# Decoder layer (linear attention, wkv, routed feed-forward): row blocks stored once and gathered from the result, wkv at other places

## The chip, the cores and the metric

The kernel runs on one core of a Trainium2 chip. The metric is the time of one execution on the device in microseconds (us). A core has five engines with programs of their own: TensorE (PE: matmuls, transposes; PEld: its weight loads), VectorE (DVE), ScalarE (ACT), GpSimd (POOL) and SyncE (SP), which only issues transfers. Each runs its program in order and waits for the others on semaphores. Transfers (DMAs) are issued by SP, ACT and POOL, each on a queue of its own, and are carried out by 16 shared DMA engines.

## The reference, cut to what matters

Four batches of 1024 tokens of 1024 channels, all float32.

```
x = x + linear_attention(layernorm(x))                    # 32 heads of 32
x = x + wkv(w, u, layernorm(x), ctx)                      # scan over the tokens, per channel
x = x + ffn(layernorm(x))

def ffn(x):                                               # x here is the normed one
    scores = einsum("bld,d->bl", x, w_r) + b_r
    _, idx = top_k(scores, l // 2)                        # 512 of 1024 tokens of a batch
    h = gelu(x_sel @ w1 + b1); out_sel = h @ w2 + b2
    return zeros_like(x).at[batch_ix, idx].set(out_sel)
```

So half of the rows of the result are the sum after wkv (called x2 below), and the other half, the chosen rows, are x2 plus the feed-forward's output.

## The kernel before

**Two phases.** `attention_phase` (from the start to about 1800 us) computes attention for batches 0 to 3 and writes the sum x1 and its normed transpose to DRAM. Beside the attention of batches 1 to 3 it does, in small pieces (`side(tick)`), all of wkv for batch 0: 16 units, eight row blocks, scores, ranks and the gather of the chosen rows. `wkv_ffn_phase` then runs the feed-forward of batches 0 to 3 on TensorE and beside it the wkv, rows and ranks of batches 1 to 3.

**Places.** The second phase is laid out by a hand-written grid. A batch of feed-forward has 8 groups (`number`, 32 in all) of 16 places (`place`, remainder `r`). In places 0 to 7 of a group TensorE does four `up` products (24 matmuls each), in 8 to 15 the `down` products (96 matmuls). ScalarE applies GELU to each up (`hidden`, L1391) and makes the high half of the value (L1395). VectorE makes the low half (`split_hidden`, L1578) at r = 3, 5, 7, 9, for which the downs wait, and adds the downs' results (L1573) at r = 11, 12, 14, 15, 0, 1. Each product is three matmuls (`product3`, L59 to L61). Within a place each engine's order is fixed: feed-forward work first, then norm and wkv work of that place.

**wkv of batch a** begins at place `wkv_at(a)`: `FIRST_LEAD` = 10 places before the feed-forward for a = 1, `LEAD` = 14 places before a batch's edge for a = 2 and 3. All its steps have fixed distances from there: a unit every 5.5 places (`unit_at`), eight row blocks (`row_at`) with 7/4 places between them, then scores, ranks, order, gather, statistics and norm (`SCORE_AT` to `XN_AT`). The whole phase begins at place `FIRST`, two before wkv.

**A row block** t of batch a (`row_sum`, L1584 to L1595) adds the 128 x 1024 block of `y` to that of x1, takes statistics and the dot product with `w_r`. SP loads the x1 block into one of four buffers, which are wkv's own `new`, `own`, `decay`, `own_v` (L1263), and the `y` block into one of two, `k` and `v` (L1272). The load of block t + 4 waits until block t's stores have landed. ACT stores the sum twice (`store_row`): to `x2_dram` (L1441), 1024 rows that each batch overwrites, and to `out` (L1442). In the attention phase SP stores both, from one buffer (L316, L317).

**Choosing.** From the scores VectorE counts ranks (`row_rank`, L1615). POOL scatters token numbers to `order_dram` by rank (`choose_rows`, L1344), SP loads the first 512 into `chosen` (L1287), POOL gathers these rows from `x2_dram` (`gather_rows`, L1353), VectorE adds a*T to `chosen` to get `mine` (`own_rows`, L1639), takes statistics (L1628) and norms (L1646). TensorE transposes the normed rows (L1757), VectorE makes their low half (`low_xt`, L1650). At the end of a batch POOL scatters the result rows by `mine` into `out` (L1359).

SP's queue also carries the weights: 1 MB for each up (L1227, four buffers) and 2 MB twice a group for the downs (L1233).

## Time and profile before

| | us |
|---|---|
| median of 3 runs | 3368.94 |
| lowest, highest | 3368.21, 3373.82 |
| the profiled execution | 3370.07 |
| its span | 3368.3 |
| TensorE busy (share of the span) | 3165.1 (94%) |
| VectorE busy | 1886.9 (56%) |
| ScalarE busy | 972.4 (29%) |
| GpSimd busy | 432.7 (13%) |
| mean granted TensorE clock | 0.973 |

The profile is one execution, recorded by the hardware. Its times count from the span's start. Matmuls overlap in TensorE's pipeline, so the recorded length of one (0.39 us) is longer than the distance between two starts. The granted clock is the share of full speed that TensorE was given. A time behind "<-" in a row is how long the engine was idle before the instruction, and what ended that.

### The profile page before, as it was taken

The numbers are of one execution on the slowest core, as the hardware profiler recorded it, in microseconds if no ns is written. First come the engines' busy times: TensorE is split into PE (matmuls) and PEld (weight loads), VectorE is DVE, ScalarE is ACT, GpSimd is POOL, SyncE is SP. The second block draws the span as 40 slices with busy tenths as digits, with TensorE's granted clock in tenths as the row PEclk, the third lists the DMA queues.
The fourth block names the chain that finished last, engine by engine and source line by source line (L and its number), as shares of the span: only waits on it lengthen the run. The fifth ranks groups of instructions, "written<-read, shape, count | busy, mean of one in ns | idle before, by whom it ended". The sixth has DMA issues, their size and how long they took to land. (4 is left out here: it accounts for less than half of the span.)

```text
span 3368.3 us, 43523 instructions
## 1 busy us (share of the span) xinstructions
PE 3165.1 (94%) x17408; PEld 2754.0 (82%) x17408; DVE 1886.9 (56%) x2955; ACT 972.4 (29%) x1717; POOL 432.7 (13%) x254
## 2 busy tenths in 40 slices
PE   6999989999899999899995999889997999899998
PEld 6997779987799878898874887668886888688886
DVE  5227563367853578544755876577855876631111
ACT  3222223322233222321112553145512454011110
POOL 3333221200222102111110000110001000010000
PEclk9999999999999999999997999889998999999999
DMA  6666646565465564677546667857686766865552
GB/s 237 260 230 244 206 158 252 213 223 177 168 230 225 194 213 159 232 304 292 201 131 222 240 230 260 317 203 252 235 328 240 258 242 235 333 240 193 194 193 100
DMA packets 226840, 763.28 MB, mean 227 GB/s; under 512 B 18256, under 2 KB 116816, under 8 KB 175440
## 3 DMA queue, kind: packets, MB, share of 16 engines
q1 hardware_dynamic: 147024, 684.97, 55.0%
q10 hardware_dynamic: 73984, 58.73, 5.2%
q0 software_dynamic: 5632, 16.80, 1.3%
q8 instruction: 139, 2.28, 0.3%
q14 instruction: 61, 0.50, 0.0%
HBM read 567.47 MB, written 192.97 MB: 226 GB/s over the span
## 5 line engine op out<-in xcount | busy, mean ns | idle before, releaser
L59 PE MATMUL att_ps<-att_w,att_act_hi 128*128 128x256 f32 x2048 | 598.7, 292 | 0.0
L60 PE MATMUL att_ps<-att_w,att_act_hi 128*128 128x256 f32 x2048 | 584.0, 285 | 0.0
L61 PE MATMUL att_ps<-att_w,att_act_lo 128*128 128x256 f32 x2048 | 583.9, 285 | 0.0
L59 PE MATMUL mix_o_ps<-mix_down_w,mix_h_hi 128*128 128x512 f32 x1024 | 410.7, 401 | 58.4 <-DVE mix_h_lo L1578 46.0
L59 PE MATMUL att_ps<-att_act_hi,att_w 128*128 128x512 f32 x1024 | 407.0, 397 | 21.4 <-issue 17.6
L59 PE MATMUL mix_hy_ps<-mix_xT_hi,mix_up_w 128*128 128x512 f32 x1024 | 402.6, 393 | 9.2 <-DVE mix_xT_lo L1650 9.2
L61 PE MATMUL mix_o_ps<-mix_down_w,mix_h_lo 128*128 128x512 f32 x1024 | 405.1, 396 | 0.0
L60 PE MATMUL mix_o_ps<-mix_down_w,mix_h_hi 128*128 128x512 f32 x1024 | 404.7, 395 | 0.0
L61 PE MATMUL att_ps<-att_act_hi,att_w 128*128 128x512 f32 x1024 | 402.4, 393 | 0.0
L60 PE MATMUL att_ps<-att_act_lo,att_w 128*128 128x512 f32 x1024 | 401.6, 392 | 0.0
L61 PE MATMUL mix_hy_ps<-mix_xT_hi,mix_up_w 128*128 128x512 f32 x1024 | 400.4, 391 | 0.0
L60 PE MATMUL mix_hy_ps<-mix_xT_lo,mix_up_w 128*128 128x512 f32 x1024 | 400.3, 391 | 0.0
L59 PEld LDWEIGHTS att_ps<-att_w,att_act_hi 128*128 128x128 f32 x2048 | 398.0, 194 | 0.0
L60 PEld LDWEIGHTS att_ps<-att_w,att_act_hi 128*128 128x128 f32 x2048 | 397.9, 194 | 0.0
L61 PEld LDWEIGHTS att_ps<-att_w,att_act_lo 128*128 128x128 f32 x2048 | 396.5, 194 | 0.0
L431 DVE SCALAR_TENSOR_TENSOR attk_kv_lo<-att_ps,attk_kv_hi 128x128 fp32r<-128x128 f32 x256 | 74.0, 289 | 456.6 <-ACT attk_kv_hi L806 456.6
L1391 ACT ACTIVATE mix_h<-mix_hy_ps,mix_b 128x512 f32<-128x512 f32 x128 | 88.2, 689 | 825.2 <-PE mix_hy_ps L61 712.1
L59 PEld LDWEIGHTS mix_o_ps<-mix_down_w,mix_h_hi 128*128 128x128 f32 x1024 | 196.5, 192 | 103.6 <-issue 36.6
L1578 DVE TENSOR_TENSOR mix_h_lo<-mix_h,mix_h_hi 128x512 fp32r<-128x512 f32 x128 | 88.3, 691 | 310.8 <-ACT mix_h_hi L1395 310.6
L59 PEld LDWEIGHTS att_ps<-att_act_hi,att_w 128*128 128x128 f32 x1024 | 193.9, 189 | 64.0 <-issue 22.3
L453 DVE RECIPROCAL att_rden<-att_rden 128x512 f32<-128x512 f32 x64 | 214.5, 3352 | 44.4 <-ACT att_rden L826 44.4
L1573 DVE TENSOR_TENSOR mix_acc<-mix_o_ps,mix_acc 128x512 f32<-128x512 f32 x224 | 151.2, 688 | 156.6 <-PE mix_o_ps L61 156.4
(200 smaller groups left out, 5035.2 us busy)
## 6 DMA issues: line engine op xcount, KB each, us to landing
mix_up_w<-w_split SPq DMA_DIRECT2D x128, 1024.0 KB, 5.1
mix_down_w<-w_split SPq DMA_DIRECT2D x64, 2048.0 KB, 7.7
att_w<-w_att SPq DMA_DIRECT2D x52, 2048.0 KB, 8.2
w_split<-attk_stage_pair SPq DMA_DIRECT2D x64, 1024.0 KB, 4.9
attk_stage_raw<-w_ffn SPq DMA_DIRECT2D x64, 512.0 KB, 9.1
w_att<-att_w SPq DMA_DIRECT2D x12, 2048.0 KB, 11.0
att_xa<-x SPq DMA_DIRECT2D x32, 512.0 KB, 4.2
both_x<-w_kvqp SPq DMA_DIRECT2D x16, 1024.0 KB, 8.1
```

The source lines that it names most:

```text
L59: pe.matmul(out, w_hi, x_hi, start=start, stop=False)
L60: pe.matmul(out, w_hi, x_lo, start=False, stop=False)
L61: return pe.matmul(out, w_lo, x_hi, start=False, stop=stop)
L431: dve.scalar_tensor_tensor(kv_lo[:, t, 0:P], bank[:, 0:P], 0.0, kv_hi[:, t, 0:P].bitcast(F32), ALU.max, ALU.subtract)
L453: dve.reciprocal(rden[:], rden[:]).then_inc(den_turned, 1)
L1391: act.activation(h[:, f % 2, :], hy_ps[:, N % 3, :], ACT.Gelu_apprx_tanh, bias=b1[:, N % 32:N % 32 + 1]).then_inc(h_ready, 1)
L1573: dve.tensor_tensor(acc[:, t, cols], o_ps[:, t, :], acc[:, t, cols], ALU.add).then_inc(added, 1)
L1578: dve.tensor_tensor(h_lo[:, f, :], h[:, f % 2, :], h_hi[:, f, :].bitcast(F32), ALU.subtract).then_inc(h_lo_ready, 1)
```

## The change

The full-height buffer `x2_dram` goes away: a summed row block is stored once, into `out`, and the chosen rows are gathered from `out`. For that the token numbers that are scattered carry the batch's offset from the start (`tok_i` for each batch), the list is loaded straight into `mine`, and `chosen` and the copy to `mine` go away. The last scatter of a batch waits for the next batch's gather. The rows of `out` for batches 1 to 3 are filled with `x` (24 transfers of 512 KB) during the attention of batches 0 to 2; the first gather waits for that. wkv begins 13, 15 and 17 places ahead for batches 1, 2 and 3 (before 10, 14, 14), and row blocks are 9/4 places apart (before 7/4).

```diff
-LEAD = 14
-FIRST_LEAD = 10
+LEADS = (0, 13, 15, 17)
...
                     if tick == ROW_AT[t] + 1:
                         sp.wait_ge(row_ready, t + 1)
                         sp.dma_start(out[0:T, :].rearrange("(p t) c -> p t c", t=TT)[:, t, :], row_x).then_inc(row_stored, 16)
-                        sp.dma_start(x2_dram.rearrange("(p t) c -> p t c", t=TT)[:, t, :], row_x).then_inc(row_stored, 16)
...
+                        if b < 3 and t == 5:
+                            piece = slice((8 + b * 8 + g) * P, (9 + b * 8 + g) * P)
+                            sp.dma_start(out[piece, :], x[piece, :]).then_inc(filled, 16)
...
                     pool.wait_ge(chosen_in, 16)
-                    pool.wait_ge(row_stored, 32 * TT)
+                    pool.wait_ge(row_stored, 16 * TT)
+                    pool.wait_ge(filled, 24 * 16)
...
-        FIRST = -FIRST_LEAD - 2
+        FIRST = -LEADS[1] - 2
...
         def wkv_at(a):
-            return (a - 1) * BATCH - (FIRST_LEAD if a == 1 else LEAD)
+            return (a - 1) * BATCH - LEADS[a]
...
         def row_at(t):
-            return unit_at(15) + 18 + 7 * t // 4
+            return unit_at(15) + 18 + 9 * t // 4
...
-                    sp.wait_ge(row_stored[t % 4], (a - 1) * 64 + t // 4 * 32)
+                    sp.wait_ge(row_stored[t % 4], (a - 1) * 32 + t // 4 * 16)
...
             def load_chosen(a):
                 sp.wait_ge(order_stored, (a + 1) * 128)
-                if a:
-                    sp.wait_ge(mine_set, a)
-                    sp.wait_ge(x2_in, a * 64)
-                sp.dma_start(chosen[:], order_dram[0:SEL, :].rearrange("(p t) a -> p (t a)", p=P)).then_inc(chosen_in, 16)
+                if a >= 2:
+                    sp.wait_ge(rows_stored, (a - 1) * 64)
+                sp.dma_start(mine[:, a % 2, :], order_dram[0:SEL, :].rearrange("(p t) a -> p (t a)", p=P)).then_inc(chosen_in, 16)
...
-                    pool.indirect_dma_start(x2[:, t, :], None, x2_dram, bass.IndirectOffsetOnAxis(chosen[:, t:t + 1], 0)).then_inc(x2_in, 16)
+                    pool.indirect_dma_start(x2[:, t, :], None, out, bass.IndirectOffsetOnAxis(mine[:, a % 2, t:t + 1], 0)).then_inc(x2_in, 16)
...
                 pool.wait_ge(added, (b + 1) * CH * 8)
-                pool.wait_ge(mine_set, b + 1)
+                pool.wait_ge(x2_in, min(b + 2, B) * 64)
...
             def store_row(a, t):
                 act.wait_ge(row_ready, a * TT + t + 1)
-                if a and t == 0:
-                    act.wait_ge(x2_in, a * 64)
-                act.dma_start(x2_dram.rearrange("(p t) c -> p t c", t=TT)[:, t, :], row_x[t % 4]).then_inc(row_stored[t % 4], 16)
                 act.dma_start(out[a * T:(a + 1) * T, :].rearrange("(p t) c -> p t c", t=TT)[:, t, :], row_x[t % 4]).then_inc(row_stored[t % 4], 16)
...
-            dve.tensor_copy(tok_i[:], tok[:]).then_inc(start_set, 1)
+            for a in range(1, B):
+                dve.tensor_scalar(tok_i[:, a, :], tok[:], float(a * T), None, ALU.add).then_inc(start_set, 1)
...
                     if w == NORM_AT:
-                        own_rows(a)
                         norm_statistics(a)
```

What moves is shown at three places. The first is ScalarE's program in the row stage of batch 2, from row block 4 to row block 7 (L1391 is the GELU; L1441 stores to `x2_dram`, shown as `x`, and L1442 to `out`). Before:

```order
L1441 DMA x<-mix_new 128x1024
L1442 DMA out<-mix_new 128x1024
L1441 DMA x<-mix_own 128x1024
L1442 DMA out<-mix_own 128x1024
L1441 DMA x<-mix_decay 128x1024
L1442 DMA out<-mix_decay 128x1024
L1391 ACTIVATE mix_h<-mix_hy_ps,mix_b 128x512
L1395 ACTIVATE mix_h_hi<-mix_h 128x512
L1441 DMA x<-mix_own_v 128x1024
L1442 DMA out<-mix_own_v 128x1024
```

and after:

```order
L1437 DMA out<-mix_new 128x1024
L1437 DMA out<-mix_own 128x1024
L1389 ACTIVATE mix_h<-mix_hy_ps,mix_b 128x512
L1393 ACTIVATE mix_h_hi<-mix_h 128x512
L1437 DMA out<-mix_decay 128x1024
L1389 ACTIVATE mix_h<-mix_hy_ps,mix_b 128x512
L1393 ACTIVATE mix_h_hi<-mix_h 128x512
L1437 DMA out<-mix_own_v 128x1024
```

Each block has one store, and the stores of blocks 6 (`decay`) and 7 (`own_v`) stand one GELU later. The second is VectorE's program at the start of the feed-forward, ahead of and behind the first split (L1578, after L1573). Before:

```order
L1503 TENSOR_SCALAR mix_own<-mix_k,mix_wu_col 128x512
L1553 TENSOR_TENSOR mix_den<-mix_den,mix_guess 128x512
L1555 SCALAR_TENSOR_TENSOR mix_den<-mix_den,mix_guess 128x512
L1578 TENSOR_TENSOR mix_h_lo<-mix_h,mix_h_hi 128x512
L1655 TENSOR_TENSOR both_x<-both_x,mix_b 128x1024
L1560 SCALAR_TENSOR_TENSOR mix_own_v<-mix_own_v,mix_den 128x512
```

and after:

```order
L1498 TENSOR_SCALAR mix_own<-mix_k,mix_wu_col 128x512
L1548 TENSOR_TENSOR mix_den<-mix_den,mix_guess 128x512
L1550 SCALAR_TENSOR_TENSOR mix_den<-mix_den,mix_guess 128x512
L1555 SCALAR_TENSOR_TENSOR mix_own_v<-mix_own_v,mix_den 128x512
L1644 TENSOR_TENSOR both_x<-both_x,mix_b 128x1024
L1507 TENSOR_TENSOR mix_new_v<-mix_new,mix_v 128x512
L1510 SCALAR_TENSOR_TENSOR both_extra<-mix_decay,both_extra,mix_new 128x512
L1516 TENSOR_TENSOR mix_den<-mix_own,both_extra 128x512
L1522 SCALAR_TENSOR_TENSOR both_extra<-mix_decay,both_extra,mix_new_v 128x512
L1528 MEMSET both_extra 128x1
L1573 TENSOR_TENSOR mix_h_lo<-mix_h,mix_h_hi 128x512
```

Five wkv instructions and a one-element write (L1528) moved ahead of the first split. The third is VectorE's program at the ranking of batch 2 (L1615 ranks, after L1610). Before:

```order
L1578 TENSOR_TENSOR mix_h_lo<-mix_h,mix_h_hi 128x512 x2
L1615 SCALAR_TENSOR_TENSOR mix_xn,mix_rank<-mix_y_tok,mix_score,mix_tie 128x1024 x4
L1578 TENSOR_TENSOR mix_h_lo<-mix_h,mix_h_hi 128x512
L1615 SCALAR_TENSOR_TENSOR mix_xn,mix_rank<-mix_y_tok,mix_score,mix_tie 128x1024 x4
L1573 TENSOR_TENSOR mix_acc<-mix_o_ps,mix_acc 128x512 x2
```

and after:

```order
L1573 TENSOR_TENSOR mix_h_lo<-mix_h,mix_h_hi 128x512 x2
L1610 SCALAR_TENSOR_TENSOR mix_xn,mix_rank<-mix_y_tok,mix_score,mix_tie 128x1024 x4
L1568 TENSOR_TENSOR mix_acc<-mix_o_ps,mix_acc 128x512 x2
L1610 SCALAR_TENSOR_TENSOR mix_xn,mix_rank<-mix_y_tok,mix_score,mix_tie 128x1024 x2
L1568 TENSOR_TENSOR mix_acc<-mix_o_ps,mix_acc 128x512 x2
```

All four splits of the group now stand ahead of the first rank; before, the fourth stood among the ranks.

## Rows read from the trace of the kernel before

**Rows 1.** ScalarE's timeline, first GELU of groups: start, length, instruction [idle before <-releaser]

```profile
2066.31 0.69 ACT L1391 ACTIVATE mix_h<-mix_hy_ps,mix_b 128x512 f32<-128x512 f32 x1 [11.29 <-PE mix_hy_ps L61]
...
2176.09 0.69 ACT L1391 ACTIVATE mix_h<-mix_hy_ps,mix_b 128x512 f32<-128x512 f32 x1 [29.63 <-PE mix_hy_ps L61]
...
2244.49 0.69 ACT L1391 ACTIVATE mix_h<-mix_hy_ps,mix_b 128x512 f32<-128x512 f32 x1 [7.30 <-PE mix_hy_ps L61]
...
2289.49 0.69 ACT L1391 ACTIVATE mix_h<-mix_hy_ps,mix_b 128x512 f32<-128x512 f32 x1 [1.46 <-PE mix_hy_ps L61]
...
2469.49 0.69 ACT L1391 ACTIVATE mix_h<-mix_hy_ps,mix_b 128x512 f32<-128x512 f32 x1 [5.85 <-PE mix_hy_ps L61]
...
2578.13 0.69 ACT L1391 ACTIVATE mix_h<-mix_hy_ps,mix_b 128x512 f32<-128x512 f32 x1 [40.47 <-PE mix_hy_ps L61]
...
2630.76 0.69 ACT L1391 ACTIVATE mix_h<-mix_hy_ps,mix_b 128x512 f32<-128x512 f32 x1 [0.82 <-PE mix_hy_ps L61]
...
2855.71 0.69 ACT L1391 ACTIVATE mix_h<-mix_hy_ps,mix_b 128x512 f32<-128x512 f32 x1 [5.85 <-PE mix_hy_ps L61]
...
2960.79 0.69 ACT L1391 ACTIVATE mix_h<-mix_hy_ps,mix_b 128x512 f32<-128x512 f32 x1 [36.94 <-PE mix_hy_ps L61]
```

**Rows 2.** Stretches of the row stages: length, busy (instructions) by engine, PEclk, DMA share, GB/s

```profile
2066.30:2176.10 109.80, 93.67 (x393) 75.89 (x392) 62.70 (x101) 15.37 (x23) 5.08 (x4) 0.91 0.85 325
2469.50:2578.10 108.60, 92.00 (x389) 74.72 (x388) 59.65 (x95) 11.04 (x17) 11.37 (x11) 0.92 0.82 324
```

**Rows 3.** Who waited for whom, TensorE, whole span: us in total, times, longest

```profile
PE mix_o_ps L59 <- DVE mix_h_lo L1578: 46.0, 10, 12.8
```

**Rows 4.** VectorE's timeline, row block 6 of batch 1 and first rank of batch 2

```profile
2138.01 1.23 DVE L1584 TENSOR_TENSOR mix_decay<-mix_decay,mix_k 128x1024 f32<-128x1024 f32 x1 [9.24 <-DMA mix_k<-y]
...
2142.04 0.69 DVE L1578 TENSOR_TENSOR mix_h_lo<-mix_h,mix_h_hi 128x512 fp32r<-128x512 f32 x1
...
2548.78 1.28 DVE L1615 SCALAR_TENSOR_TENSOR mix_xn<-mix_y_tok,mix_score,mix_tie 128x1024 f32<-128x1024 f32 x1 [11.96 <-DMA mix_y_tok<-score]
```

**Rows 5.** SyncE's timeline, issues of transfers in the row stage of batch 1

```profile
2117.08 0.49 SPq L1233 DMA_DIRECT2D mix_down_w<-w_split  x1
...
2121.04 0.43 SPq L1227 DMA_DIRECT2D mix_up_w<-w_split  x1
2121.52 0.43 SPq L1272 DMA_DIRECT2D mix_k<-y  x1
```

**Rows 6.** DMA queues in the stretch 2085 to 2150, all 16 engines

```profile
DMA packets 6160, 24.39 MB, mean 375 GB/s; under 512 B 604, under 2 KB 1116, under 8 KB 5151
```

**Rows 7.** DMA issues of the whole span: count, KB each, median us to landing

```profile
x<-att_x_tok SPq DMA_DIRECT2D x32, 512.0 KB, 3.0
...
mix_k<-y SPq DMA_DIRECT2D x12, 512.0 KB, 7.7
...
out<-mix_decay ACTq DMA_DIRECT2D x6, 512.0 KB, 10.3
```

**Rows 8.** VectorE's timeline, statistics of the gathered rows of batch 2

```profile
2591.33 1.29 DVE L1628 BATCH_NORM_STATS2 mix_stats<-both_x 128x6 f32<-128x512 f32 x2 [5.59 <-DMA both_x<-x,both_chosen]
```

**Rows 9.** The stretch ahead of the second split, columns as in rows 2

```profile
1848.15:1851.36 3.21, 3.21 (x16) 2.66 (x15) 3.12 (x5) 3.18 (x5) 0.00 (x0) 1.00 0.88 324
```

**Rows 10.** VectorE's timeline, start of the feed-forward: p scan and third split

```profile
1853.11 1.28 DVE L1527 TENSOR_TENSOR_SCAN both_extra<-mix_decay,both_extra,mix_new_v 128x512 f32<-128x512 f32 x1
...
1858.03 0.69 DVE L1578 TENSOR_TENSOR mix_h_lo<-mix_h,mix_h_hi 128x512 fp32r<-128x512 f32 x1
```

**Rows 11.** ScalarE's timeline, fourth GELU of the feed-forward

```profile
1858.63 0.69 ACT L1391 ACTIVATE mix_h<-mix_hy_ps,mix_b 128x512 f32<-128x512 f32 x1 [1.63 <-PE mix_hy_ps L61]
```

**Rows 12.** Who waited for whom, 1430 to 1560, row stage of the attention phase

```profile
DVE both_x L546 <- DMA both_x<-y: 33.2, 8, 10.2
...
PE att_ps L59 <- DVE attk_kv_lo L432: 6.1, 3, 3.6
```

**Rows 13.** A stretch of the attention of batch 1, columns as in rows 2

```profile
500.00:550.00 50.00, 50.00 (x425) 50.00 (x424) 16.79 (x49) 17.01 (x46) 13.25 (x5) 1.00 0.72 269
```

More of the change, by code:

```diff
@@ L64, in attention_phase @@
 def attention_phase(nc, shared, x, w_kvqp, b_p, consts_mask, x1_dram, kT_dram, ctxT, w_in, u_in, wr_in, br_in, w_ffn, w_att, w_split,
[L65 removed]
+                    tie_in, tok_in, ident_in, y_dram, score_dram, order_dram, out):
     with ExitStack() as ctx:
         m = Tools(nc, ctx, "att", shared["tools"])
[L72 removed]
+        x2, extra, mine, mv, rstd, ident = (shared[n] for n in ("x2", "extra", "mine", "mv", "rstd", "ident"))
         area = x2[:].rearrange("p a n -> p (a n)")
@@ L1103, in wkv_ffn_phase @@
 def wkv_ffn_phase(nc, shared, kT_dram, ctxT, x1_dram, w_in, u_in, wr_in, br_in, w_split, b1_in, b2_in, tie_in, tok_in,
-                  y_dram, x2_dram, score_dram, order_dram, out):
+                  y_dram, score_dram, order_dram, out):
     with ExitStack() as ctx:
         m = Tools(nc, ctx, "mix", shared["tools"])
-        x2, chosen, mine, mv, rstd, ident = (shared[n] for n in ("x2", "chosen", "mine", "mv", "rstd", "ident"))
+        x2, mine, mv, rstd, ident = (shared[n] for n in ("x2", "mine", "mv", "rstd", "ident"))
         acc = m.sb("acc", [P, ST, C])
```

49 lines of the change are left out of this document (19 added, 30 removed).

## The prediction

> **What bounds the kernel now.** I read the page's slices first (TensorE busy 9 tenths almost everywhere), then the stretches, then who waited for whom, then single rows of VectorE and of the SyncE queue around the places where TensorE is not full. The feed-forward part consists of 32 groups (16 places each). The first GELU of a group is a clock for them: 2244.49 to 2289.49 [rows 1] is 45.0 us, and TensorE is full in such a group. Around the three batch edges groups take longer. From 2066.31 to 2176.09 two groups take 109.8 us where 90.0 would do: 19.8 us too long for batch 1; in the same way 18.6 for batch 2 and 15.1 for batch 3 [rows 1]. I call these the row stages: in them the eight row blocks of a batch are summed, stored, scored. The groups behind, with gather, statistics and transposes, take 68.4 us (23.4 too long, batch 1) and 52.6 us (7.6, batch 2) [rows 1]. In the row stages of batches 1 and 2 TensorE is busy only 93.67 of 109.8 and 92.00 of 108.6 us, at a granted clock of 0.91 and 0.92, and the DMA share is 0.85 and 0.82 [rows 2]. So TensorE bounds, and stands still where it waits for the low half of the hidden values, which VectorE makes (46.0 us in all [rows 3]).
>
> Why VectorE is late: its program is in order, and row sums stand ahead of the splits. At 2138.01 a row sum had idled 9.24 us for `y` [rows 4]. That load was issued at 2121.52, 16.4 us before, behind 2 MB of down weights (2117.08) and 1 MB of up weights (2121.04) on the same SyncE queue [rows 5]. The stretch 2085 to 2150 moved 24.39 MB at 375 GB/s [rows 6]. For batch 2 it then idled 11.96 us for the scores at 2548.78 [rows 4], with the fourth split behind them; batch 3 looks alike.
>
> **One store a row instead of two.** Eight stores of 0.524 MB go per batch: 4.2 MB, at 375 GB/s 11.2 us of transfer time in a stretch that is full. A block is reloaded only when its store has landed; with two stores that took 10.3 us at the median, while a 512 KB store alone lands in 3.0 [rows 7]. I take 7 us, between them, since weights still run beside it: 3 us less on each of four store-reload chains a batch.
>
> **Rows spaced 9/4 instead of 7/4 places.** A place is 45.0/16 = 2.8 us. Row 0 to row 4 are now 9 places apart, 25 us, instead of 7, 20 us. The chain needs 4.0 (row work: 2138.01 to the split at 2142.04 [rows 4]) + 7 (store) + 7.7 (load of `y` [rows 7]) = 19 us; before it was 4.0 + 10.3 + 7.7 = 22 against 20. Bandwidth says the same: from the first `y` load to row 7 there were 13 places, 36.6 us, for 29 blocks of 0.524 MB (8 of `y`, 5 of x1, 16 stores; 15.2 MB) and 6.8 MB of weights (8.4 a group: four of 1.05, two of 2.1), 22 MB: 59 us at 375 GB/s. Now 16 places, 45 us, for 21 blocks and 8.4 MB, 19.4 MB: 52 us. The last stores (1 MB) need not be done by then and row 7 has about 5 us of slack before its split is wanted, so the two now nearly meet. Also, ScalarE had the store of row 6 ahead of the first GELU of a group in batches 2 and 3; it now stands behind it.
>
> What stays of the row stage: row 0 always waits for the last turned `y` to be stored and reloaded, and the split behind it comes 2 to 4 us late. With the lower clock after it, that is 4 to 6 us a batch. For batch 2 the ranking now stands behind the fourth split instead of ahead of it, so the 11.96 us wait no longer holds TensorE. For batch 3 it keeps its place, but the scores start on time and the wait shrinks to 1 to 4 us. So I take back 14 of 19.8 us, 15 of 18.6, and 9.5 of 15.1: 38.5 us. Ends: nothing, and all 53.5 us.
>
> **The tail behind the ranking.** From the first rank to the start of the statistics the chain took 2591.33 - 2548.78 = 42.6 us [rows 4, 8]: eight ranks, eight scatters, load of the list, four gathers. Gathering from `out` instead of `x2` changes no size, and the dropped copy of the list costs VectorE under 0.2 us. Ranking and statistics keep their distance of 14 places, but for batch 1 and 3 also their places in the group; for batch 2 both move 2 places later. There the chain has about 39 us, and its delay now falls on the fourth split and on the first wkv instructions of batch 3, which stand ahead of it. Batch 1, which ranks 4 places later in the group than batch 2 did, pays 23.4 us for its tail, batch 2 paid 7.6 [rows 1]. Half of that difference of 15.8, less a little: batch 2 gives back 6.5 us (ends 0 and 15.8). Batches 1 and 3: 0.
>
> **wkv begins 13 places before the feed-forward instead of 10.** Nothing is saved ahead of it: VectorE begins with the same instructions. But ahead of its first split now stand the final product, new_v, q scan, denominator, p scan: VectorE was busy 3.12 us from 1848.15 to 1851.36 with the first four and the last tenth of a bias add [rows 9], plus 1.28 for the p scan [rows 10]: 4.4 us; at the later splits 5 to 6, since a pair of places holds more there. There was no cover: the third split started at 1858.03 [rows 10], the fourth GELU (TensorE through with the group's ups) at 1858.63 [rows 11], and TensorE wants the third split 6 matmuls, 1.4 us, after that. So 4.2 us of idleness, and with the clock that falls after it 6 us lost (ends 0, if VectorE's order has slack that I miss, and 10).
>
> **Attention.** Its own row stage has one buffer, so each reload waits for both stores. VectorE idled 33.2 us for row loads, and TensorE 6.1 us behind it [rows 12]. I take 2 us back (0 to 8). The 24 fills of `out` (512 KB each, DRAM to DRAM) go out on SyncE's queue without a wait, one per column block (8 tiles of 27 matmuls; at 425 matmuls in 50 us [rows 13] some 25 us), in batches 0 to 2. No row shows such a transfer: from below it costs nothing, since TensorE is busy 50.00 of 50 us there at a DMA share of 0.72 [rows 13]; from above I bound it by a load's or store's landing with nothing beside it, 3.0 us [rows 7], for each of the 24, 72 us. I take nothing: the weights that stand behind it are loaded a whole column block ahead, and a quarter of the DMA time is free.
>
> The other waits (scatter on the gathers, list load on the previous scatter, gather on `filled`) are on work that is over by tens of microseconds.
>
> **Sum.** 38.5 - 6.5 - 6 + 2 = 28 us. The profiled run took 3370.07 us, its span 3368.3, the median is 3368.9, so 1.1 below the profiled run; 3370.1 - 28 - 1.1 = 3341 us.
>
> **A rule against it.** Rows 5 show the late `y` load behind 3 MB in its own queue, while the stores were in ScalarE's. The Trainium skill (DMA: Bandwidth & Descriptors, Queues, rings and completion order) says that each engine takes turns between the queues that have work, packet by packet. By that rule a store in another queue only halves a load's pace while both have packets, and the weights ahead of it in its own queue stay; the sum would be nearer rival A's than mine.
>
> **Rivals.**
> A, rows still late: the 16.4 us of that load are mostly 3 MB of its own queue; the spacing moves some loads to other sides of the weights, but half of the lateness stays. Then the rows give back 19 us, not 38.5, and the time is 3370 - 1 - 8.5 = about 3361 us. For it: the stretch stays near full (19.4 MB in 45 us). Chance 0.13.
> B, the tail and the start cost nothing: VectorE's backlog is absorbed, as it was for batch 3. 38.5 + 4 = 42.5 us: 3326 us. Chance 0.15.
> C, the fills hurt: each stands on the one SyncE queue that also feeds the stage copies, on which ScalarE waits in order. It would have to cost TensorE 28/24 = 1.2 us a piece to cancel the gain, and at 3.0 us a piece gives 3341 + 72 = 3413 us. Against: the full TensorE stretches above. Chance 0.07.
> D, the stages trade places: later ranks and a late start of the groups take all that the rows gave, 3369 us. Chance 0.05.
> The forecast has 0.60, with its own range 3326 to 3352.
>
> A measurement can tell about 0.2%, 6.7 us, from no change, so "faster" is below 3362. Forecast and B give 0.75, of A (3361, at the border) half: faster 0.82, same 0.11, slower 0.07. The range goes from B with a little of its better side, 3322, to A, 3362.
>
> **What would show it.** Groups that hold the rows of batch 1, 2 and 3 should take 96, 94 and 96 us for two instead of 110, 109 and 105; the wait of 9.24 us for `y` should be gone, that of row 0 (8 us) should stay; the batch 2 tail should grow from 52.6 to about 59 us; the first group should be 6 us longer, with a TensorE wait on the split's low half near 1860; attention up to its last batch should be unchanged to 1 us. The prediction is wrong if the `y` loads of rows 4 to 7 still take 10 us and more, or if attention is longer.

## The result

| | before | after |
|---|---|---|
| median (executions) | 3369.14 (6) | 3344.57 (6) |
| lowest, highest | 3368.21, 3373.82 | 3342.78, 3348.04 |
| profiled execution | 3370.07 | 3344.48 |
| its span | 3368.3 | 3342.7 |
| granted TensorE clock | 0.973 | 0.976 |

The ratio is 0.9925, 95% interval 0.9913 to 0.9937: 25 us faster, where 28 were forecast (3341, range 3322 to 3362). The total is near the forecast, but attention gave 12 us more than its term and batch 2 14 us less than its two. That these cancel is luck.

### The profile page after: what moved, and what is told of

It is laid out like the page before. It is cut to its first block and busy times, and to the rows that moved or that the text cites. A ratio compares the mean times of both kernels' runs of the same rounds, so it can differ in the third digit from the quotient of the medians.

```text
span 3342.7 us, 43509 instructions
## 1 busy us (share of the span) xinstructions
PE 3160.7 (95%) x17408; PEld 2750.3 (82%) x17408; DVE 1887.7 (56%) x2953; ACT 973.8 (29%) x1718; POOL 432.1 (13%) x254
## 5 line engine op out<-in xcount | busy, mean ns | idle before, releaser
L58 PE MATMUL mix_o_ps<-mix_down_w,mix_h_hi 128*128 128x512 f32 x1024 | 410.7, 401 | 45.5 <-issue 24.3
L1389 ACT ACTIVATE mix_h<-mix_hy_ps,mix_b 128x512 f32<-128x512 f32 x128 | 88.3, 690 | 782.1 <-PE mix_hy_ps L60 773.5
L1573 DVE TENSOR_TENSOR mix_h_lo<-mix_h,mix_h_hi 128x512 fp32r<-128x512 f32 x128 | 88.4, 691 | 319.9 <-ACT mix_h_hi L1393 319.9
L1568 DVE TENSOR_TENSOR mix_acc<-mix_o_ps,mix_acc 128x512 f32<-128x512 f32 x224 | 151.3, 688 | 152.0 <-PE mix_o_ps L60 151.8
## 6 DMA issues: line engine op xcount, KB each, us to landing
w_att<-att_w SPq DMA_DIRECT2D x12, 2048.0 KB, 11.8
```

The lines of the kernel that those rows point to most:

```text
L58: pe.matmul(out, w_hi, x_hi, start=start, stop=False)
L1389: act.activation(h[:, f % 2, :], hy_ps[:, N % 3, :], ACT.Gelu_apprx_tanh, bias=b1[:, N % 32:N % 32 + 1]).then_inc(h_ready, 1)
L1568: dve.tensor_tensor(acc[:, t, cols], o_ps[:, t, :], acc[:, t, cols], ALU.add).then_inc(added, 1)
L1573: dve.tensor_tensor(h_lo[:, f, :], h[:, f % 2, :], h_hi[:, f, :].bitcast(F32), ALU.subtract).then_inc(h_lo_ready, 1)
```

## The profile after

ScalarE's timeline, first GELU of groups (the rows that answer to [rows 1]; L1389 is now the GELU). Columns: start, length, instruction, and in brackets the idle time before it:

```profile
1829.07 0.69 ACT L1389 ACTIVATE mix_h<-mix_hy_ps,mix_b 128x512 f32<-128x512 f32 x1
...
1876.82 0.69 ACT L1389 ACTIVATE mix_h<-mix_hy_ps,mix_b 128x512 f32<-128x512 f32 x1 [8.55 <-PE mix_hy_ps L60]
...
2056.82 0.69 ACT L1389 ACTIVATE mix_h<-mix_hy_ps,mix_b 128x512 f32<-128x512 f32 x1 [3.13 <-PE mix_hy_ps L60]
...
2151.05 0.69 ACT L1389 ACTIVATE mix_h<-mix_hy_ps,mix_b 128x512 f32<-128x512 f32 x1 [27.88 <-PE mix_hy_ps L60]
...
2219.65 0.69 ACT L1389 ACTIVATE mix_h<-mix_hy_ps,mix_b 128x512 f32<-128x512 f32 x1 [8.20 <-PE mix_hy_ps L60]
...
2444.60 0.69 ACT L1389 ACTIVATE mix_h<-mix_hy_ps,mix_b 128x512 f32<-128x512 f32 x1 [8.52 <-PE mix_hy_ps L60]
...
2547.83 0.69 ACT L1389 ACTIVATE mix_h<-mix_hy_ps,mix_b 128x512 f32<-128x512 f32 x1 [32.81 <-PE mix_hy_ps L60]
...
2611.33 0.69 ACT L1389 ACTIVATE mix_h<-mix_hy_ps,mix_b 128x512 f32<-128x512 f32 x1 [7.30 <-PE mix_hy_ps L60]
...
2835.84 0.69 ACT L1389 ACTIVATE mix_h<-mix_hy_ps,mix_b 128x512 f32<-128x512 f32 x1 [14.02 <-PE mix_hy_ps L60]
...
2933.26 0.69 ACT L1389 ACTIVATE mix_h<-mix_hy_ps,mix_b 128x512 f32<-128x512 f32 x1 [26.92 <-PE mix_hy_ps L60]
...
2986.69 0.69 ACT L1389 ACTIVATE mix_h<-mix_hy_ps,mix_b 128x512 f32<-128x512 f32 x1 [15.34 <-PE mix_hy_ps L60]
```

The first two rows are groups 0 and 1, the next three stand around batch 1's edge (group 5, 7, 8), then 13, 15, 16 for batch 2 and 21, 23, 24 for batch 3. Differences of such rows give the table of stages, in us, for both kernels:

| stage | before | after | change | forecast |
|---|---|---|---|---|
| start to the first GELU (attention) | 1843.0 | 1829.1 | -13.9 | -2 |
| group 0 | 43.3 | 47.8 | +4.5 | +6 |
| batch 1, row stage | 109.8 | 94.2 | -15.6 | -14 |
| batch 1, tail | 68.4 | 68.6 | +0.2 | 0 |
| batch 2, row stage | 108.6 | 103.2 | -5.4 | -15 |
| batch 2, tail | 52.6 | 63.5 | +10.9 | +6.5 |
| batch 3, row stage | 105.1 | 97.4 | -7.7 | -9.5 |
| batch 3, tail | 51.2 | 53.4 | +2.2 | 0 |

The rest (the plain groups and the end) differs by less than 1 us in all. The stretches, in the columns of [rows 2] (row stage and tail of batch 1, row stage of batch 2):

```profile
2056.80:2151.10 94.30, 89.78 (x390) 73.49 (x390) 58.86 (x94) 11.12 (x18) 3.90 (x3) 0.98 0.86 333
2151.10:2219.60 68.50, 51.82 (x226) 42.32 (x225) 43.25 (x70) 26.20 (x36) 17.80 (x16) 0.85 0.57 208
2444.60:2547.80 103.20, 93.04 (x389) 75.66 (x388) 59.80 (x96) 11.06 (x17) 9.99 (x9) 0.95 0.78 285
```

In batch 1's row stage the clock is 0.98 instead of 0.91 and TensorE idles 4.5 us instead of 16; in its tail the clock is 0.85 (0.88 before). In batch 2's row stage TensorE still idles 10 us at 0.95.

Who waited for whom, TensorE, whole span (answers to [rows 3]; us in total, times, longest):

```profile
PE mix_o_ps L58 <- issue: 24.3, 5, 10.9
PE mix_o_ps L58 <- DVE mix_h_lo L1573: 21.2, 6, 9.7
```

The waits for the low half fell from 46.0 to 21.2 us. A second kind, which the view calls "issue", rose to 24.3 us (12.5 in 2 before). VectorE's timeline shows what it is. Row block 6 of batch 1; then for batch 2 row block 0, row block 7, the first rank, an add of down products, the statistics of the gathered rows:

```profile
2115.46 1.23 DVE L1579 TENSOR_TENSOR mix_decay<-mix_decay,mix_k 128x1024 f32<-128x1024 f32 x1 [4.24 <-DMA mix_k<-y]
...
2460.00 1.22 DVE L1579 TENSOR_TENSOR mix_new<-mix_new,mix_k 128x1024 f32<-128x1024 f32 x1 [7.88 <-DMA mix_k<-y]
...
2506.83 1.23 DVE L1579 TENSOR_TENSOR mix_own_v<-mix_own_v,mix_v 128x1024 f32<-128x1024 f32 x1 [3.90 <-DMA mix_v<-y]
...
2523.68 1.28 DVE L1610 SCALAR_TENSOR_TENSOR mix_xn<-mix_y_tok,mix_score,mix_tie 128x1024 f32<-128x1024 f32 x1 [7.94 <-DMA mix_y_tok<-score]
...
2528.88 0.69 DVE L1568 TENSOR_TENSOR mix_acc<-mix_o_ps,mix_acc 128x512 f32<-128x512 f32 x1
...
2569.97 0.69 DVE L1623 BATCH_NORM_STATS2 mix_stats<-both_x 128x6 f32<-128x512 f32 x1 [9.18 <-DMA both_x<-out,both_mine]
```

TensorE's timeline, the waits that go with them, ahead of them one in group 0:

```profile
1846.81 0.84 PE L1734 MATMUL mix_hy_ps<-both_ident,mix_own_v 128*128 128x128 f32 x3 [2.93 <-DVE mix_own_v L1555]
...
2529.67 0.76 PE L58 MATMUL mix_o_ps<-mix_down_w,mix_h_hi 128*128 128x512 f32 x1 [5.16 <-issue]
...
2579.95 0.77 PE L58 MATMUL mix_o_ps<-mix_down_w,mix_h_hi 128*128 128x512 f32 x1 [9.72 <-DVE mix_h_lo L1573]
```

The wait of 9.24 us for `y` in batch 1 [rows 4] is 4.24 us. Over all three batches, though, row blocks 1 to 7 wait 28.4 us for `y` where they waited 34.1: batch 1 fell from 15.5 to 7.7 us, batch 2 rose from 9.3 to 11.7, batch 3 stayed (9.3, 9.0). In batch 2 the ranks stand ahead of the adds (L1568). VectorE waited 7.94 us for the scores, did four ranks, and only then added at 2528.88; TensorE had idled 5.16 us when it began at 2529.67, 0.1 us after the first of these adds (0.69 us each) was over: it wanted the bank that the add empties. At 2569.97 the statistics wait 9.18 us for the gathered rows, which holds the fourth split, and TensorE loses 9.72 us.

## The experiments

Runs 1 to 4, 5 to 8 and 9 to 12 were taken on three chips, where the kernel before had medians of 3367.15, 3371.34 and 3366.47. So kernels are compared by their ratio to it (changed kernel: 0.9925). 0.001 is 3.4 us. Stages are read from one profiled execution each, as above, and that execution can lie off its kernel's median: 7 us above in run 1 (3340.78; the three others took 3332 to 3334), 10 us below in run 9. "Edge" is row stage plus tail. A difference of under 5 us between single traces is no finding by itself.

**1. The store alone.** The changed kernel with

```diff
-LEADS = (0, 13, 15, 17)
+LEADS = (0, 10, 14, 14)
...
-            return unit_at(15) + 18 + 9 * t // 4
+            return unit_at(15) + 18 + 7 * t // 4
```

> The changed kernel with the old places (wkv 10, 14 and 14 places ahead, row blocks 7/4 apart): the single store, the gather from the result and the fills alone. Theory 1 (mine: the transfer time of the second store and its 3 us on each store-reload chain are about half of the row stages' gain, the spacing the other half): two groups of a row stage 102, 100.5 and 100 us for batches 1, 2, 3 (109.8, 108.6, 105.1 before), tails as before (68, 53, 51), start as before (43.3), attention 10 to 14 us shorter as in the changed kernel: about 3369 - 13 - 20 = 3336 us, below the changed kernel. Theory 2 (the y loads are late for the weights ahead of them in their own queue, the store in the other queue hardly matters): row stages as before (110, 109, 105), only attention shorter: 3355 us.

Measured: 3333.39, ratio 0.9895 (0.988 to 0.991): faster than the changed kernel. Row stages 105.3, 101.5, 95.6; tails 68.5, 53.1, 54.2; group 0 42.8; first GELU at 1832.0. Theory 1 holds in total, though batch 1's row stage is 3 us longer than it said. The single store gives 4.5, 7.1 and 9.5 us in the row stages.

**2. The places alone.** The kernel before with

```diff
-LEAD = 14
-FIRST_LEAD = 10
+LEADS = (0, 13, 15, 17)
...
-            return unit_at(15) + 18 + 7 * t // 4
+            return unit_at(15) + 18 + 9 * t // 4
```

> The kernel before with the new places (wkv 13, 15 and 17 ahead, row blocks 9/4 apart), with both stores and the gather from the buffer of their own, without fills. Theory 1: row stages 102, 106 and 101 us, attention unchanged (0), start 47.8, tails 68.5, 63.5, 53.5 as in the changed kernel: 3369 + 4.5 + 0.2 + 10.9 + 2.2 - 8 - 3 - 4 = 3372 us. Theory 2 (spacing does it all): row stages as in the changed kernel (94, 103, 97.5): 3369 + 17.8 - 28.6 = 3358 us.

Measured: 3379.16, ratio 1.0034 (1.0023 to 1.0045): slower than before. Row stages 103.0, 110.2, 105.9; tails 69.0, 67.7, 48.2; group 0 48.1; first GELU at 1841.2. Theory 1 (3372) is the nearer, but it had too much relief in the rows. The spacing does not do it all; in batches 2 and 3 it makes the row stages longer by 1.6 and 0.8 us, and batch 2's tail by 15.1. Only batch 1's row stage gains (6.8 us, and 15.6 with both). The waits of row blocks 1 to 7 for `y` became longer in all, 45.8 us against 34.1; in run 1 they became shorter, 20.1.

**3 and 4. Every lead one up; batches 2 and 3 one down.** The changed kernel with

```diff
-LEADS = (0, 13, 15, 17)
+LEADS = (0, 14, 16, 18)
```

> The changed kernel with wkv one place earlier for every batch (14, 16, 18 for 13, 15, 17). Theory 1 (where ranking and tail stand in the group sets the tail: earlier is cheaper, as batch 3 with lead 17 pays 8 us for its tail, batch 2 with 15 pays 18.5, batch 1 with 13 pays 23.6): tails 2 to 5 us shorter in batches 1 and 2, the start 1 to 2 us longer: 3338 us. Rival (a place earlier moves the same waits onto other splits and adds; the sum of row stage and tail stays): 3344 us within 3.

and with

```diff
-LEADS = (0, 13, 15, 17)
+LEADS = (0, 13, 14, 16)
```

> The changed kernel with wkv one place later for batches 2 and 3 (14, 16 for 15, 17), batch 1 unchanged. Theory 1: tail of batch 2 2 to 4 us longer, of batch 3 3 us longer: 3350 us. Rival (batch 2 was cheap with 14 places before, its tail cost 7.6 us; the move to 15 is what cost 10.9 us, so 14 gives it back): batch 2 5 to 10 us shorter: 3338 us.

Measured: 3349.99, ratio 0.9948 (0.9931 to 0.9966), and 3349.25, 0.9938 (0.9923 to 0.9953). One up: edges 166.7, 160.6, 156.3 (changed kernel 162.8, 166.7, 150.8): batch 2 gained 6.1 us, the others lost 3.9 and 5.5. Neither theory. The total is not told apart from the changed kernel's, nor is that of run 4. Group 0 takes only 42.4 us in run 3, but begins 6.6 us later, together 1.3 us longer, as theory 1 had it. One down: 162.1, 167.4, 154.8: batch 2 does not get its cheap tail back, so the rival falls; theory 1 has batch 3 (4.0 us longer), but not batch 2 (0.7). Run 4 and run 1 have the same lead for batch 2 (14) and differ there in the spacing alone: 167.4 against 154.6. **With the lead kept, the wider spacing costs batch 2 12.8 us.** But it also moves the ranks from place 7 of their group to place 10, and the statistics from 5 to 8, since 7 steps of 9/4 are 15 places and 7 of 7/4 are 12. Which of the two costs, the rows or where the chain ends, comes with run 7.

Why shows when the edge is cut into pieces. ScalarE's and VectorE's timelines of run 1 (GELU of groups 13 and 16; row blocks 0 and 7, first rank, statistics):

```profile
2453.58 0.69 ACT L1389 ACTIVATE mix_h<-mix_hy_ps,mix_b 128x512 f32<-128x512 f32 x1 [5.85 <-PE mix_hy_ps L60]
...
2608.17 0.69 ACT L1389 ACTIVATE mix_h<-mix_hy_ps,mix_b 128x512 f32<-128x512 f32 x1 [0.83 <-PE mix_hy_ps L60]
```

```profile
2468.90 1.23 DVE L1579 TENSOR_TENSOR mix_new<-mix_new,mix_k 128x1024 f32<-128x1024 f32 x1 [7.80 <-DMA mix_k<-y]
...
2508.97 1.22 DVE L1579 TENSOR_TENSOR mix_own_v<-mix_own_v,mix_v 128x1024 f32<-128x1024 f32 x1
...
2525.22 1.29 DVE L1610 SCALAR_TENSOR_TENSOR mix_xn<-mix_y_tok,mix_score,mix_tie 128x1024 f32<-128x1024 f32 x1 [8.04 <-DMA mix_y_tok<-score]
...
2568.64 0.69 DVE L1623 BATCH_NORM_STATS2 mix_stats<-both_x 128x6 f32<-128x512 f32 x1 [6.04 <-DMA both_x<-out,both_mine]
```

In us behind group 13's first GELU, batch 2, worked out from such rows:

| | row block 0 | row block 7 | first rank | statistics | next batch's first GELU |
|---|---|---|---|---|---|
| before (14, 7/4) | 15.3 | 59.1 | 79.3 | 121.8 | 161.3 |
| after (15, 9/4) | 15.4 | 62.2 | 79.1 | 125.4 | 166.7 |
| 1: one store (14, 7/4) | 15.3 | 55.4 | 71.6 | 115.1 | 154.6 |
| 4: one store (14, 9/4) | 15.3 | 61.8 | 77.2 | 127.1 | 167.4 |
| 2: two stores (15, 9/4) | 14.9 | 66.5 | 84.8 | 136.0 | 177.9 |

The last piece is nearly constant: 37 to 44 us in all 14 traces and all three batches, wherever the statistics stand in the group. What differs is when the statistics can start, and that goes back to the last row block and to the piece from first rank to statistics (40.8 to 51.2 us, run 9 aside). Of the 12.8 us between runs 1 and 4 the rows take 6.3 and the piece from rank to statistics 6.5. With one store the rows need 40.1 us (run 1); spaced 9/4 they take 46.8 (after), since 15 places of 2.8 us are 42.2 on the grid, where 12 were 33.8. Before the change, with two stores, they took 43.8 us.

The wider spacing also changed the order in SyncE's program. Its timeline for batch 2, first in the changed kernel: the `y` load of row block 2, the x1 load of row block 4 (`mix_new`, shown as from `x`), weights, the `y` load of row block 3. The x1 load waits until the store of row block 0 has landed, which it did at 2468.8. Then the same two loads in run 1, `y` first, and last VectorE's row block 3 in the changed kernel:

```profile
2461.25 0.32 SPq L1271 DMA_DIRECT2D mix_k<-y  x1
2468.80 0.32 SPq L1262 DMA_DIRECT2D mix_new<-x  x1
2469.16 0.48 SPq L1226 DMA_DIRECT2D mix_up_w<-w_split  x1
2469.68 0.43 SPq L1271 DMA_DIRECT2D mix_v<-y  x1
```

```profile
2474.78 0.32 SPq L1271 DMA_DIRECT2D mix_v<-y  x1
2478.10 0.32 SPq L1262 DMA_DIRECT2D mix_new<-x  x1
```

```profile
2479.75 1.23 DVE L1579 TENSOR_TENSOR mix_own_v<-mix_own_v,mix_v 128x1024 f32<-128x1024 f32 x1 [5.16 <-DMA mix_v<-y]
```

At 7/4 the `y` load of row block 3 goes out ahead of that x1 load, at 9/4 behind it and behind 1 MB of weights (place `row_at(1) + 1` against `row_at(0) + 2`). In the changed kernel row block 3 waits 5.16 us for `y` in batch 2 and 5.06 in batch 3. In the others with 9/4 it waits 0 to 7.4 us there, in those with 7/4 at most 0.38. In batches 2 and 3 of all kernels with one store the rows take 37.8 to 42.4 us at 7/4 and 42.6 to 46.8 at 9/4.

**5. New places for batch 1 only.** Row blocks 9/4 apart and 13 ahead for batch 1, 7/4 and 14 for batches 2 and 3 (the offsets behind `row_at` become functions of the batch):

```diff
-LEADS = (0, 13, 15, 17)
+LEADS = (0, 13, 14, 14)
+SPACING = (0, 9, 7, 7)
...
-            return unit_at(15) + 18 + 9 * t // 4
+            return unit_at(15) + 18 + SPACING[a] * t // 4
```

> The changed kernel with its new places for batch 1 only (13 ahead, 9/4), and the old ones for batches 2 and 3 (14 ahead, 7/4). From the runs so far the stages are independent of each other: batch 1 as in the changed kernel (start 47.8, row stage 94, tail 68.6), batches 2 and 3 as with the single store at the old places (101.5 and 53, 95.6 and 54): 6 us less than that run's 3333.4, so 3327 us, faster than both kernels and than the single store alone. Rival (batch 1's earlier wkv is paid for at the start and in attention's last groups, nothing is won): 3333 us or more.

Measured: 3334.43, ratio 0.9889 (0.9872 to 0.9905). Group 0 47.9, edges 162.2, 156.1, 151.5: every stage as expected within about 2 us. It beats the changed kernel. But the time is not the 3327 us that was expected: it stands where the rival had it (3333 or more). Against run 1 the trace has batch 1's edge 11.6 us shorter (162.2 against 173.8) and group 0 5.1 us longer, but the ratios differ by 0.0006 only: not told apart. Run 1's trace is that of its slowest execution, so a part of the 11.6 us may be that execution's.

**6. The same, 15 ahead, statistics one place further behind.**

```diff
-LEADS = (0, 13, 15, 17)
+LEADS = (0, 13, 15, 15)
+SPACING = (0, 9, 7, 7)
+STAT = (0, 0, 1, 1)
...
+            return gather_at(a) + 4 + STAT[a]
```

> As the run with new places for batch 1 only, but batches 2 and 3 begin 15 places ahead and their statistics stand one place further from the ranks (15 places instead of 14): the statistics keep their place in the group (5), rows and ranks stand one place earlier in it. Theory (the chain from the first rank to the gathered rows takes 43 to 46 us, and 14 places are 39 us, so each tail waits for it; a place more gives 2.8 us of that wait back): tails of batches 2 and 3 51 and 51 us, 2 to 5 us less in all: 3324 us. Rival (what counts is the place of the ranks, and earlier rows meet more waits for the y loads): 3327 us or up to 3335.

Measured: 3336.33, ratio 0.9893 (0.9875 to 0.991), same as run 5. Edges of batches 2 and 3 157.4 and 153.8. The statistics wait of batch 2 fell from 6.8 to 4.2 us and the edge did not shrink: row block 0 did not start sooner (15.3 us behind the group's GELU with 14 and with 15 ahead). The theory's 2 to 5 us are not there.

**7. Spacing 8/4.** Batches 2 and 3 at 15 ahead, 8/4 apart. This was meant to put ranks and statistics back to places 7 and 5 of their groups, but it does not: 7 steps of 8/4 are 14 places, two more than 12, and the lead takes only one of them back. They stand at 8 and 6, and VectorE's program shows it: one split of a group stands between the second and the third rank, as in run 3's batch 2, and not between the fourth and the fifth, as before the change.

```diff
-LEADS = (0, 13, 15, 17)
+LEADS = (0, 13, 15, 15)
+SPACING = (0, 9, 8, 8)
```

> The changed kernel with batches 2 and 3 begun 15 places ahead and row blocks 8/4 apart (batch 1 as in the changed kernel). Ranks and statistics of batch 2 stand at places 7 and 5 of their groups, as in the kernel before, instead of 9 and 7. Theory 1 (the places of ranks and statistics in the group set row stage and tail together): batch 2 row stage 100, tail 53; batch 3 96 and 53: about 3331 us. Theory 2 (the wider spacing itself costs, whatever the places): batch 2 row stage and tail together 160 to 166 us: 3338 us or more.

Measured: 3346.90, ratio 0.993 (0.9912 to 0.9948). Edges 161.0 and 154.7. The numbers are theory 2's, but they do not speak for it, since the places were not restored. Sorted by the place of the first rank in its group, the edges of all kernels with one store (run 9 aside) show what matters:

| first rank at place | batch 2 | batch 3 |
|---|---|---|
| 5 | 155.3 (run 10) | 143.7 (run 10) |
| 6 | 157.4 (run 6) | 153.8 (run 6), 156.3 (run 3, 9/4) |
| 7, rows 7/4 | 154.6, 156.1 (runs 1, 5) | 149.9, 151.5 (runs 1, 5) |
| 7, rows 9/4 | no run | 150.8 (after), 150.6 (runs 8, 11, 12) |
| 8, rows 8/4 | 161.0 (run 7) | 154.7 (run 7) |
| 8, rows 9/4 | 160.6 (run 3), 164.5 (run 8) | 154.8 (run 4) |
| 9 | 166.7 (after), 167.9 (runs 11, 12) | no run |
| 10 | 167.4 (run 4) | no run |

At the same place the spacing makes no difference that these traces resolve: batch 3 at place 7, both batches at place 8. From place 7 to 8 the edge grows by some 3 to 6 us with either spacing, and in batch 2 by about as much again to place 9. So the spacing costs by pushing the end of the chain later, and a lead that grows by as many places as the spacing adds takes the cost back (batch 3, 17 ahead; batch 1 kept its place 11 in the same way, and its edge even fell). For batch 2 this was not run. Earlier than place 7 there is no rule in the table.

Against run 5, row block 7 of batch 2 comes only 0.7 us later; the score wait (11.2 us against 8.0) and the wait for the gathered rows (11.8 against 6.8) are longer. The small store of the scores on SyncE's queue landed in 7.8 us instead of 4.7; 1 MB of weights had been issued 1.0 us ahead of it there, 3.5 us in run 5. That this is the reason was not tested.

**8. Statistics two places later.** Batch 2 at 16 ahead, statistics 16 places behind the ranks.

```diff
-LEADS = (0, 13, 15, 17)
+LEADS = (0, 13, 16, 17)
+SPACING = (0, 9, 9, 9)
+STAT = (0, 0, 2, 0)
...
+            return gather_at(a) + 4 + STAT[a]
```

> The changed kernel with batch 2 begun 16 places ahead instead of 15 and its statistics 16 places behind the ranks instead of 14 (ranks at place 8 of their group, statistics at 8), batches 1 and 3 unchanged. With 16 ahead and 14 places between them the row stage took 98.0 us and the tail 62.6. Theory 1 (the wait for the gathered rows stands ahead of the splits because the chain of 43 to 46 us does not fit into 14 places, 39 us; with 16, 45 us, it is gone): tail 62.6 - 5 to 9 = 54 to 58 us, time 3335 us. Theory 2 (statistics at place 8 leave too little room for norm and transposes ahead of the next batch, as in batch 1 and in the run with 14 ahead: 65 to 68 us): tail 65 to 68 us, time 3344 us.

Measured: 3347.81, ratio 0.993 (0.9913 to 0.9947). Batch 2's row stage 100.5, tail 64.0. VectorE's wait shrank from 10.4 us (run 3, batch 2) to 4.2, the tail did not (62.6 there). Theory 1 falls, theory 2 is about right: taking the wait off VectorE by standing later gains nothing, since the norm starts later too.

**9. The list known in advance.** The gathers of the changed kernel no longer wait for scatter and list load:

```diff
             def gather_rows(a):
-                pool.wait_ge(chosen_in, 16 * (a + 1))
...
-                    pool.indirect_dma_start(x2[:, t, :], None, out, bass.IndirectOffsetOnAxis(mine[:, a % 2, t:t + 1], 0)).then_inc(x2_in, 16)
+                    pool.indirect_dma_start(x2[:, t, :], None, out, bass.IndirectOffsetOnAxis(tok_i[:, a, t:t + 1], 0)).then_inc(x2_in, 16)
```

> The changed kernel, with the gathers of batches 1 to 3 by a list that is known from the start (a part of the token numbers) instead of the chosen one; the chosen list is still scattered and loaded, but the gather does not wait for it, so the rows that the feed-forward takes are other ones. Theory 1 (the batch edge is one chain: last row block, +15 to 17 us first rank, +43 to 46 us statistics, +39 to 41 us first GELU of the next batch; what shortens it shortens the edge): statistics 8 to 11 us sooner, and the edges shorter by most of it, 5 to 10 us each: 3315 to 3328 us. Theory 2 (TensorE's own work sets the edge, the chain only hides behind it; the waits of VectorE for the gathered rows cost nothing): 3344 us within 5.

Measured: 3330.17 (3319.78 to 3334.30), ratio 0.9894 (0.9878 to 0.9909): 10 us less than the changed kernel by the ratios, 24.7 between the profiled executions (this one is the kernel's fastest). GELU of groups 13 and 16; GpSimd's last scatter and first gather; the statistics:

```profile
2439.57 0.69 ACT L1389 ACTIVATE mix_h<-mix_hy_ps,mix_b 128x512 f32<-128x512 f32 x1 [8.52 <-PE mix_hy_ps L60]
...
2590.83 0.69 ACT L1389 ACTIVATE mix_h<-mix_hy_ps,mix_b 128x512 f32<-128x512 f32 x1 [5.81 <-PE mix_hy_ps L60]
```

```profile
2537.87 0.95 POOL L1342 DMA_INDIRECT order<-mix_tok_i,mix_rank_i  x1 [0.30 <-issue]
...
2539.13 0.98 POOL L1350 DMA_INDIRECT both_x<-out,mix_tok_i  x1 [0.30 <-issue]
```

```profile
2551.22 0.69 DVE L1623 BATCH_NORM_STATS2 mix_stats<-both_x 128x6 f32<-128x512 f32 x1 [0.50 <-DMA both_x<-out,mix_tok_i]
```

The gather goes out 1.3 us behind the last scatter instead of 11.4 (2546.41 to 2557.83 in the changed kernel), and VectorE waits 0.50 us instead of 9.18. Batch 2's edge is 151.3 us instead of 166.7, the others 158.1 and 146.6 instead of 162.8 and 150.8, 4.7 and 4.2 less. That other rows are gathered did not make the gathers quicker: the last of each batch landed in 8.5, 7.8 and 14.7 us (9.3, 8.0 and 13.7 in the changed kernel). Nothing of TensorE's work was touched, so theory 2 is out: the chain through the list is on the path. How much it is worth scatters (10 to 25 us); theory 1's window was 16 to 29, so by the ratios it promised too much.

**10. As run 5, 16 ahead.**

```diff
-LEADS = (0, 13, 15, 17)
+LEADS = (0, 13, 16, 16)
+SPACING = (0, 9, 7, 7)
+STAT = (0, 0, 2, 2)
...
+            return gather_at(a) + 4 + STAT[a]
```

> As the run with new places for batch 1 only (13 ahead, 9/4), but batches 2 and 3 begin 16 places ahead (row blocks 7/4 apart, statistics 16 places behind the ranks). By the chain: row block 0 starts 5.6 us sooner (9.6 us behind the first GELU of its group instead of 15.3, as in the runs with 16 ahead), the rows take 40 us, then 16, 44 and 40 to 44: edge of batch 2 150 to 154 us instead of 156, batch 3 the same 148 to 150 instead of 151.5: 3329 us. Rival (what is won at row block 0 is lost at the ranks and at the next batch's first group, as it was with 9/4 rows and 16 ahead, where the last two parts were 18 to 21 and 43 to 44 us): 3334 us or more.

Measured: 3328.61 (3322.54 to 3337.29), ratio 0.9884 (0.9868 to 0.99). Edges 166.8, 155.3, 143.7 (run 5: 162.2, 156.1, 151.5). In batch 2 row block 0 starts at 9.4 us instead of 15.4, but the last two pieces take 46.7 and 41.4: won and lost again, as the rival has it. Batch 3, with no wkv behind it, keeps 7.8 us. It has the best ratio of all kernels run, clearly below the changed one's, not told apart from runs 1 and 5.

**11. Two stores in attention.** The changed kernel with the second store back in the first phase alone:

```diff
                         sp.dma_start(out[0:T, :].rearrange("(p t) c -> p t c", t=TT)[:, t, :], row_x).then_inc(row_stored, 16)
+                        sp.dma_start(x2_dram.rearrange("(p t) c -> p t c", t=TT)[:, t, :], row_x).then_inc(row_stored, 16)
```

> The changed kernel, with the second store of each row block put back in the attention phase alone (to a buffer that nobody reads); the gather stays as changed. Theory 1 (the one store is worth 8 to 13 us in attention, because there is one row buffer and VectorE's row sums, with kv work behind them, wait for the reload): the first GELU of the feed-forward 8 to 13 us later (1829 before it), the rest unchanged: 3354 us. Theory 2 (attention became shorter for another reason, the fills or the gather): 3344 us.

Measured: 3349.51, ratio 0.995 (0.9937 to 0.9964), 8 us above the changed kernel's. First GELU 1837.5, 8.4 us later. The row stage lies between two marks of TensorE, both in the attention of batch 3. Its timeline for the changed kernel, then VectorE's wait for row loads between 1430 and 1560; then the same of run 11:

```profile
1346.06 0.87 PE L946 MATMUL att_ps<-both_ident,att_xa 128*128 128x128 f32 x3 [5.74 <-DVE att_act_lo L426]
...
1680.87 0.76 PE L58 MATMUL att_ps<-att_act_hi,att_w 128*128 128x512 f32 x1 [4.41 <-issue]
```

```profile
DVE both_x L548 <- DMA both_x<-y: 18.1, 7, 5.1
```

```profile
1348.13 0.87 PE L947 MATMUL att_ps<-both_ident,att_xa 128*128 128x128 f32 x3 [5.74 <-DVE att_act_lo L427]
...
1690.21 0.77 PE L58 MATMUL att_ps<-att_act_hi,att_w 128*128 128x512 f32 x1 [4.40 <-issue]
```

```profile
DVE both_x L549 <- DMA both_x<-y: 33.0, 8, 10.7
```

334.8 us with one store, 342.1 with two (before: 343.1; run 2: 342.0; the other runs with one store 332.1 to 335.1). Theory 1, near the lower end of its 8 to 13 us.

**12. Fills doubled.**

```diff
                             sp.dma_start(out[piece, :], x[piece, :]).then_inc(filled, 16)
+                            sp.dma_start(spare[piece, :], x[piece, :]).then_inc(filled, 16)
```

> The changed kernel with each of the 24 fills issued twice, the second time into a buffer that nobody reads. Theory 1 (a fill of 512 KB from DRAM to DRAM costs nothing, since a quarter of the DMA time is free): first GELU of the feed-forward at 1829 within 2 us, 3344 us. Theory 2 (a fill costs something that the gain in attention hid): each costs 0.2 us or more, attention 5 us or more longer: 3349 us or more.

Measured: 3346.66, ratio 0.9937 (0.9923 to 0.9951): 4 us above the changed kernel's with intervals that overlap. The first GELU is at 1833.0, 3.9 us later, but the mark at 1346.06 is at 1350.50 here and at 1350.12, 1349.14 and 1349.40 in runs 1, 4 and 5, which have single fills. So neither theory is shown: 24 more transfers cost at most what executions differ by anyway. That the fills cost nothing is not shown to better than 0.2 us a piece.

## Why the prediction was right in total, and wrong in its terms

**What bounds the kernel: half right.** VectorE's order with row sums and ranks ahead of splits costs TensorE its idle time; the waits are where the rows said. What the prediction missed is that row stage and tail are not two bills: a chain runs through both into the next batch's first group, and its last piece takes about 40 us whatever the places. For the part through the list run 9 shows this. For the part ahead of the ranks it is argued: in runs 6 and 10 batch 2 gained nothing from earlier places.

**One store: right in its mechanism.** Landing times, whole span (count, KB each, median us; answers to [rows 7]):

```profile
mix_k<-y SPq DMA_DIRECT2D x12, 512.0 KB, 8.0
...
out<-x SPq DMA_DIRECT2D x24, 512.0 KB, 7.6
...
out<-mix_decay ACTq DMA_DIRECT2D x6, 512.0 KB, 8.3
```

I took 7 us for the store: it landed in 8.3 for this buffer, and in 7.5, 5.9 and 6.7 for the other three (9.7 to 10.9 before). The `y` loads hardly got faster (7.7 before, 8.0 after; those of row blocks 4 to 7 10.7 and 10.3 at the mean, and 9.5 in run 1 at the old places). On that the trace agrees with the rule I had weighed against the change (the Trainium skill, DMA: Bandwidth & Descriptors, Queues, rings and completion order): a load keeps its place behind the weights in its own queue. But the reload chain is store plus load, and the store's part shrank. With the old spacing the single store alone gives back 21 us in the row stages (run 1). **Rival A** (3361, the rows give 19 us) is wrong in its time, but its mechanism is half of what happened: the rows gave 28.7 us, midway between its 19 and my 38.5, and most of the waiting for `y` stayed.

**Spacing 9/4: the step that failed.** The prediction priced the rows as pure relief: chain 19 us against 25, bytes 52 us against 45. The chain used the median landing of a `y` load, 7.7 us, though that median holds the first loads of each batch as well; the loads of row blocks 4 to 7 took 6.5 to 14.4 us after the change, 8 of 12 of them 10 us or more (7 of 12 before). That was its own sign of being wrong, and it came out. Nor did it see that the `y` load of row block 3 would fall behind one that waits for a store. The wider spacing made the waits for `y` longer, not shorter: 28.4 us with it, 20.1 without (run 1), and with two stores 45.8 and 34.1; only batch 1's fell. Besides, the three places added between row 0 and row 7 (8.4 us) push ranks and gather back. The prediction saw that batch 2 ranks two places later and charged 6.5 us to the tail for it, but kept the row stage's gain of 15 us beside that. Batch 2 was forecast at -15 and +6.5, together -8.5; it came out at -5.4 and +10.9, together +5.5. With spacing and places as before it is -6.6 (run 1).

**"The 11.96 us wait no longer holds TensorE" (batch 2): wrong.** The ranks now stand behind the fourth split, but ahead of the adds, and TensorE waits for the banks: 5.16 us at 2529.67. That part of the wait did not go away, it changed its victim.

**Tail of batch 2: sign right, too small** (+10.9 for +6.5, inside its ends of 0 and 15.8). I took half of the difference between batch 1 and batch 2.

**Batch 1: -15.6 for -14.** Of this -4.5 is the store alone and -6.8 the places alone; together they give 4.3 more than the sum, which single traces do not resolve (with one store and 13 ahead this row stage took 93.7 to 96.9 us in ten traces). Starting three places sooner moves row block 0 from 26.4 to 20.6 us behind its group's GELU. **Batch 3: -7.7 and +2.2 for -9.5 and 0.** The single store alone gives -9.5 and +3.0, and the places nothing: its ranks kept their place. The wait for the scores shrank from 8.8 to 3.25 us, as forecast (1 to 4).

**Start: +4.5 for +6.** The place was wrong: the idle time of 2.93 us is at 1846.81, at a turn of `y` that waits for `own_v`, at the end of group 0's ups, and not at the third split near 1860.

**Attention: -13.9 for -2.** 8.3 us lie between the two marks, and the store accounts for 7.3 of them (run 11): near the end "8" of my bounds. I had set TensorE's 6.1 us of waits [rows 12] against "2", though the whole cause went away: TensorE has no wait on that line there any more, and the granted clock of the stretch 1430 to 1560 is 1.00 instead of 0.99. The other 5.4 us lie ahead of 1346, where kernels that do the same differ by 4.5 us (1345.66 to 1350.12); with the two kernels without fills at 1351.5 and 1352.2 a gain of some us through the fills can't be excluded, and has no reason that I could show. The fills landed in 7.6 us at the median, where I had bounded one by 3.0.

**Rivals.** B was right on neither point (start and tail cost 4.5 and 10.9 us); its sum counted 4 us for attention where the forecast's had 2. C: no sign of it. D, the stages trade places, is what batch 2 did. In the sum: attention gave 12 us more than forecast, batch 2 14 less, batch 3 4 less, batch 1 and the start 1.4 and 1.5 more.
